# Half rows with two places, and eight kept gates, in a two-layer graph kernel

## The edit

Rows 0 to 7 are held as halves. Their first halves (columns 0 to 1023) have two places, `rows` and `firsts`; their second halves have one place. All rows from 8 on have one place, as before. The freed memory holds `kept`, eight gates of 128x512: batch 0 writes them with one more sigmoid each, and the later batches copy them to PSUM with ScalarE and have no gate matmul for these chunks. The pieces come in a new order, the second halves of rows 0 to 7 first and most of their first halves last; 12 pieces instead of 10 stand ahead of the first group. The reload of rows 12 to 15 moves from the second phase of the mix into the window's loads, and the loads of the next batch follow single pieces.

```diff
 LN_EPS = 1e-5
 LEFT_PARTS = (0, 0, 0, 1, 1, 1, 2, 2)
 RIGHT_PARTS = (0, 1, 2, 0, 1, 2, 0, 1)
-EARLY = 6
-LEAD = 10
+KEPT = (13, 16, 19, 22, 25, 28, 31, 34)
+LEAD = 12
 LAST_BETWEEN = 4
 SPREAD = (6, 7, 4, 5, 0, 8, 9, 10, 11, 12, 13, 14, 15, 1, 2, 3)
 
 
-BEHIND = (3, 2, 2, 2, 2, 2, 2, 1, 2, 1, 1, 2)
+BEHIND = (2, 2, 2, 2, 2, 2, 2, 1, 2, 1, 1, 1)
+FILL = (6, 7, 4, 5, 0, 1, 2, 3)
+FILL_FRONT = 2
 BY_ONES = 1
 SPAN = 2 * CHUNK
 IN_MIX = ((0, 1), (2,), (3,))
...
             ("free", [4, 5, 6, 7], 0, 8), ("free", [0, 1, 2, 3], 0, 4),
             diagonals(8), ("turn_y",), ("norm", 0),
-            ("rows", 1, [15, 8, 12, 13, 14]), ("free", [12, 13, 14, 15], 8, 16),
+            ("rows", 1, [15, 8, 12, 13, 14]),
             ("rows", 1, [9, 10, 11]), ("leave", 1), ("norm", 1)]
 
 
+def spread_pieces(T):
+
+    half = T // 2
+    later = [(m, h) for m in range(half, T) for h in range(2)]
+    return [(m, 1) for m in range(half)] + [(m, 0) for m in FILL[:FILL_FRONT]] + later + [(m, 0) for m in FILL[FILL_FRONT:]]
+
+
 def window_loads():
 
 
 
-    return [("free", [8, 9, 10, 11], 8, 12)]
+    def free(rows, lo, hi):
+        return [("free", rows, lo, hi)]
+
+    def behind(lo, hi):
+        return [("behind", k) for k in range(lo, hi)]
+
+    return free([8, 9, 10, 11], 8, 12) + behind(0, 10) + free([12, 13], 8, 16) + behind(10, 11) + free([14, 15], 8, 16) + behind(11, 16)
 
 
 def chunk_groups(first, alone, chunks):
...
     spread_order = list(SPREAD)
-    freed = [n for n, m in enumerate(spread_order) if m >= EARLY]
-    pieces = [(m, h) for m in spread_order for h in range(G // 2)]
+    pieces = spread_pieces(T)
+    starts = [min(n for n, (_, k) in enumerate(pieces) if k == h) for h in range(G // 2)]
+    ends = [max(n for n, (_, k) in enumerate(pieces) if k == h) for h in range(G // 2)]
+    behind_piece = [(n, m, h) for n, (m, h) in enumerate(pieces) if (m < T // 2 and h) or (m >= T // 2 and (m, 1 - h) in pieces[:n])]
     NP = len(pieces)
...
 
-    def place(row, par):
-
-        return row if row >= EARLY or par == 0 else T + row
-
-    def loads(row, b, t, n):
+    def loads(row, b, n):
 
         again = reloads[row]
-        return 16 * ((1 + again) * (b if row >= EARLY else t) + (1 if n == 1 else 1 + again))
+        return 16 * ((1 + again) * (b if row >= HALF else b // 2) + (1 if n == 1 else 1 + again))
 
...
 
-        rows = sb("rows", [P, T + EARLY, N])
+        rows = sb("rows", [P, T, N])
+        firsts = sb("firsts", [P, HALF, N // 2])
+        kept = sb("kept", [P, len(KEPT), CW])
...
+        def cell(row, par, lo, hi):
+
+            if row < HALF and par and hi <= N // 2:
+                return firsts[:, row, lo:hi]
+            return rows[:, row, lo:hi]
...
 
+        def landed(row, par):
+
+            return firsts_in[row] if row < HALF and par else adj_in[row]
+
+        def formed(b, c):
+
+            return NCH * b - len(KEPT) * max(b - 1, 0) + c + 1 - (sum(k <= c for k in KEPT) if b else 0)
+
         block = ctx.enter_context(nc.Block())
...
@@ -343,10 +383,10 @@
 
                 if not last:
                     if spread_before:
-                        sp.wait_ge(row_used, T * b)
+                        sp.wait_ge(piece_done, NP * b)
                     else:
                         sp.wait_ge(u_ready, 2)
-                    for row in range(EARLY):
+                    for row in range(HALF):
                         load_row(b + 1, t + par, 1 - par, row)
 
 
...
                 sp.wait_ge(y_ready, PHASES * b + PHASES)
-                for step in loads_behind:
+                for step in sorted([step for step in loads_behind if step[0] == "free"], key=lambda step: step[1][0] >= HALF) if last else loads_behind:
                     if step[0] == "free":
                         for row in step[1]:
                             load_again(b, par, row, step[2], step[3])
-                    elif not last:
-                        load_next(b, t, par, step[1])
+                    else:
+                        load_behind(b, t, par, step[1])
 
             def load_again(b, par, row, lo, hi):
 
-                sp.dma_start(rows[:, place(row, par), lo * P:hi * P], adj_rows[b, row][:, lo * P:hi * P]).then_inc(
-                    adj_in[place(row, par)], 16)
-
-            def load_next(b, t, par, n):
-
-                sp.wait_ge(row_used, T * b + freed[n] + 1)
-                load_row(b + 1, t + par, 1 - par, spread_order[freed[n]])
+                sp.dma_start(cell(row, par, lo * P, hi * P), adj_rows[b, row][:, lo * P:hi * P]).then_inc(landed(row, par), 16)
+
+            def load_behind(b, t, par, k):
+                n, m, h = behind_piece[k]
+                sp.wait_ge(piece_done, NP * b + n + 1)
+                if m < HALF:
+                    load_second(b + 1, m)
+                else:
+                    load_row(b + 1, t + par, 1 - par, m)
 
             def behind_the_spread(b, t, par, spread_before=True):
-                for n in range(sum(step[0] == "next" for step in loads_behind), T - EARLY):
-                    load_next(b, t, par, n)
                 if spread_before:
                     sp.wait_ge(stored, 16 * b)
                 sp.dma_start(xs[:, 1 - par], x_tiles[b + 1]).then_inc(x_in[1 - par], 16)
 
             sp.dma_start(u_in, u.rearrange("(p t) r -> p t r", p=P)).then_inc(u_in_done, 16)
-            for row in range(T):
+            for row in range(HALF):
+                load_row(0, 0, 0, row)
+            for row in range(HALF):
+                load_second(0, row)
+            for row in range(HALF, T):
                 load_row(0, 0, 0, row)
...
+                if j == HALF and g < G // 2:
+                    for i in blocks:
+                        pe.wait_ge(seconds_in[i], 16 * (b + 1))
                 if b == 0 and c - 3 in ON_POOL:
                     pe.wait_ge(flip_out, ON_POOL.index(c - 3) + 1)
                 elif since(b, c) >= 3:
...
                 last.then_inc(flip_ready, 1)
 
             def gate_chunk(b, c):
 
+                if b and c in KEPT:
+                    return
                 j, g, blocks = chunks[c]
                 w = P * len(blocks)
...
-                    pe.wait_ge(x1_ready, PHASES * b + m // HALF + 1)
-                    pe.wait_ge(adj_in[place(m, par)], loads(m, b, t, 2))
+                pe.wait_ge(x1_ready, PHASES * b + m // HALF + 1)
+                if m < HALF and h:
+                    pe.wait_ge(seconds_in[m], 16 * (b + 1))
+                else:
+                    pe.wait_ge(landed(m, par), loads(m, b, 2))
                 for q in range(2):
                     g = 2 * h + q
                     last = pe.matmul(ps_o[C * q:C * q + C, h, :], xs[:, par, m, :],
-                                     rows[:, place(m, par), g * CW:(g + 1) * CW],
-                                     start=(m == spread_order[0]), stop=(m == final), skip_group_check=True)
-                if h == G // 2 - 1:
-                    last.then_inc(row_used, 1)
+                                     cell(m, par, g * CW, (g + 1) * CW),
+                                     start=(n == starts[h]), stop=(n == ends[h]), skip_group_check=True)
+                last.then_inc(piece_done, 1)
 
...
@@ -736,15 +788,23 @@
         @block.scalar
         def _(act):
             def gate(b, c):
-                act.wait_ge(gate_ready, NCH * b + together(b, c) + 1)
-                act.activation(gated(b, c), gated(b, c), ACT.Sigmoid).then_inc(gate_done, 1)
+                w = P * len(chunks[c][2])
+                if b and c in KEPT:
+                    act.wait_ge(k_done, NCH * b + c - 2)
+                    act.wait_ge(gate_kept, KEPT.index(c) + 1)
+                    act.copy(gated(b, c), kept[:, KEPT.index(c), 0:w]).then_inc(gate_done, 1)
+                else:
+                    act.wait_ge(gate_ready, formed(b, together(b, c)))
+                    if c in KEPT:
+                        act.activation(kept[:, KEPT.index(c), 0:w], gated(b, c), ACT.Sigmoid).then_inc(gate_kept, 1)
+                    act.activation(gated(b, c), gated(b, c), ACT.Sigmoid).then_inc(gate_done, 1)
 
             def degrees(b):
                 act.wait_ge(col_ready, b + 1)
                 act.copy(sums[:, :], ps_c[:, :] if b else ps_o[:, 0, :]).then_inc(col_out, 1)
 
```

More of the change, by code:

```diff
@@ L239, in graph_layers @@
         ps_v = pb("ps_v", [P, CW])
[L242 to L249, removed]
+        spare = firsts[:, :, :].rearrange("p r n -> p (r n)")
+        u_in = spare[:, 0:T * R].rearrange("p (t r) -> p t r", r=R)
+        u_rest = spare[:, 512:512 + T * R].rearrange("p (t r) -> p t r", r=R)
+        u_rest2 = spare[:, 1024:1024 + T * R].rearrange("p (t r) -> p t r", r=R)
+        u_part = spare[:, 1536:1536 + 3 * T * R // 2].bitcast(BF16).rearrange("p (s t r) -> p s t r", s=3, r=R)
+        u_stack = spare[:, N:2 * N].bitcast(BF16).rearrange("p (e t s r) -> p e t s r", e=2, t=T, r=R)
+        def cell(row, par, lo, hi):
```

(56 more changed lines are left out.)

## What the kernel has to compute

```python
Ws = 0.5 * (W + swapaxes(W, -1, -2))          # W is adj
A = sigmoid(U @ U.T)                          # the same for all batches
K = Ws * A[None]
d = rsqrt(maximum(K.sum(axis=-1), 1e-12))
K = K * d[:, :, None] * d[:, None, :]
x = layernorm(x + w_scale * einsum('bnm,bmc->bnc', K, x))
support = einsum('bnf,fo->bno', x, weight)
x = layernorm(x + einsum('bmn,bmo->bno', adj, support) + bias)
```

## Baseline

| what | value |
|---|---|
| time, median of 3 runs | 866.06 us (864.64 to 870.96) |
| profiled execution, its time | 872.58 us |
| its span | 870.7 us |
| TensorE busy | 834.6 us (96%) |
| VectorE busy | 569.6 us (65%) |
| ScalarE busy | 317.7 us (36%) |
| GpSimd busy | 247.6 us (28%) |
| DMA, mean over the span | 261 GB/s |
| load of a full row of adj, 1024 KB, from issue to landing | 7.0 us, median of 128 |

### One profiled run, no edit

One profiled execution on the slowest core, in us unless ns is written; L12 is line 12 of the kernel. 1 busy time (PEld: TensorE's weight loads), 2 busy tenths in 40 slices (PEclk: granted clock), 3 DMA queues, 4 the chain that ended last, 5 costly groups with the idle time before them and its releaser, 6 DMA issues.

```text
span 870.7 us, 13615 instructions
## 1 busy us (share of the span) xinstructions
PE 834.6 (96%) x4904; PEld 423.1 (49%) x4904; DVE 569.6 (65%) x1548; ACT 317.7 (36%) x672; POOL 247.6 (28%) x163
## 2 busy tenths in 40 slices
PE   4899999999999999999989999999999999999996
PEld 3454445553455534555335544455445553455533
DVE  4981379646796378863778637875489646896246
ACT  4563233441334423434234332353234441444300
POOL 1520048200580007700256003740048100670000
PEclk9999999999999999999999999999999999999998
DMA  8990988659867698568965689765997759850861
GB/s 335 420 340 16 354 333 287 240 176 369 303 218 290 213 375 281 181 271 274 384 221 192 245 301 373 260 230 173 361 338 258 291 172 371 303 168 2 270 237 24
DMA packets 79841, 227.56 MB, mean 261 GB/s; under 512 B 38688, under 2 KB 38816, under 8 KB 63392
## 3 DMA queue, kind: packets, MB, share of 16 engines
q1 hardware_dynamic: 79328, 226.65, 71.8%
q10 hardware_dynamic: 448, 0.07, 0.0%
HBM read 222.50 MB, written 4.19 MB: 260 GB/s over the span
## 4 chain that ended last, share of the span: by engine, by line
PE 84%; DMA 10%; DVE 3%; SPq 1%; issue 1%; POOL 0%; ACT 0%; DVEq 0%
PE ps_a L564 24%; PE ps_o L617 21%; DMA rows<-in_adj 10%; PE ps_t L546 9%; PE ps_t L481 7%; PE ps_c L546 4%; PE ps_c L481 4%; PE ps_a L502 3%; PE ps_o L697 2%; PE ps_v L502 2%; PE ps_o L628 2%; PE ps_v L603 1%; PE ps_o L481 1%; PE ps_c L522 1%; SPq L336 1%; PE ps_c L510 1%
## 5 line engine op out<-in xcount | busy, mean ns | idle before, releaser
L454 POOL TENSOR_TENSOR shared<-shared,rows 128x1024 f32<-128x1024 f32 (+7 forms) x140 | 226.2, 1616 | 496.7 <-ACT shared L786 444.6
L617 PE MATMUL ps_o<-rows,xs 128*64 128x512 f32 x896 | 215.0, 606 | 1.3 <-issue 0.9
L740 ACT ACTIVATE ps_a<-ps_a 128x512 f32<-128x512 f32 (+2 forms) x188 | 89.4, 518 | 251.0 <-PE ps_a L502 251.0
L564 PE MATMUL ps_a<-rows,shared 128*64 128x512 f32 x640 | 176.4, 600 | 0.0
L856 DVE TENSOR_TENSOR rows<-rows,ps_t 128x512 f32<-128x512 f32 (+3 forms) x195 | 111.5, 608 | 29.3 <-PE ps_t L481 29.3
L481 PEld LDWEIGHTS ps_t<-ident,rows 128*128 128x128 f32 x669 | 73.1, 143 | 85.9 <-issue 57.8
L617 PEld LDWEIGHTS ps_o<-rows,xs 128*64 128x64 f32 x896 | 56.5, 137 | 111.4 <-issue 111.4
L867 DVE SCALAR_TENSOR_TENSOR rows<-rows,ps_a 128x512 f32<-128x512 f32 (+2 forms) x188 | 106.9, 604 | 2.2 <-ACT ps_a L740 0.8
L481 PE MATMUL ps_t<-ident,rows 128*128 128x128 f32 x669 | 98.5, 285 | 9.5 <-DMA rows<-in_adj 4.9
L564 PEld LDWEIGHTS ps_a<-rows,shared 128*64 128x64 f32 x640 | 50.1, 136 | 92.0 <-issue 85.2
L764 ACT COPY shared<-ps_t 128x512 f32<-128x512 f32 x64 | 34.5, 595 | 146.8 <-PE ps_t L546 146.8
(11 more groups left out here) (126 smaller groups left out, 846.5 us busy)
## 6 DMA issues: line engine op xcount, KB each, us to landing
rows<-in_adj SPq DMA_DIRECT2D x128, 1024.0 KB, 7.0
rows<-in_adj SPq DMA_DIRECT2D x128, 512.0 KB, 7.8
rows<-in_adj SPq DMA_DIRECT2D x64, 256.0 KB, 9.0
xs<-in_x SPq DMA_DIRECT2D x8, 512.0 KB, 6.8
out<-xs SPq DMA_DIRECT2D x7, 512.0 KB, 3.8
out<-xs SPq DMA_DIRECT2D x2, 128.0 KB, 2.1
out<-xs SPq DMA_DIRECT2D x4, 64.0 KB, 1.7
rows<-in_L_gnn_U SPq DMA_DIRECT2D x1, 128.0 KB, 2.2
```

Source lines behind the costliest of these rows:

```text
L454: pool.tensor_tensor(acc, acc, rows[:, place(j, par), lo * P:hi * P], ALU.add).then_inc(acc_step, 1)
L564: product = pe.matmul(ps_a[C * half:C * half + C, phase, :], z[:, i], moving, start=first, stop=True, skip_group_check=True)
L617: last = pe.matmul(ps_o[C * q:C * q + C, h, :], xs[:, par, m, :], rows[:, place(m, par), g * CW:(g + 1) * CW], start=(m == spread_order[0] ...
L740: act.activation(gated(b, c), gated(b, c), ACT.Sigmoid).then_inc(gate_done, 1)
```

## A guess before measuring

TensorE was taken to bound the kernel nearly everywhere, VectorE after the change. Seven windows give 12.6 us, lower-clock windows 2 more, less about 2 in batch 0 and 1 for late rows: 11.6 off 866.06, so 854.5 us (847 to 863).

## Measured

The kernel now needs 2.2% more time.

The kernel after takes 887.21 us (886.39 to 890.39, 4 runs), the kernel before 866.80 us in the same count of runs. The ratio is 1.0219, with a 95% interval of 1.0192 to 1.0246: the change made the kernel 20 us slower.

A forecast was written before the change was run, and what follows sets the result against it.

The forecast's parts named there:

- most of the waits for loads would go: TensorE before chunks in each window: most idle time goes, 1.1 us in the clean stretch, 2.8 us in the worse.
- the strongest way to the other side: Load queue: second halves and reload ahead of rows 8 to 11, each 1 us late; about 882 us; slower by over 1%: 0.07.
- two more pieces ahead delay VectorE's first add: Window start: two more pieces, 1.87 us, precede VectorE's first add; VectorE sets the pace, still 1.8 us a window saved.
- 1.7 us of TensorE in each window: Gates in each window: eight gate matmuls per batch go, at 0.43 us for two or 0.22 us for one.
- batch 0 with 2 us: Batch 0: loses about 2 us because eight more sigmoids stand in ScalarE's queue ahead of the gates.
- 2 us from the windows where the clock fell: Worse windows with their lower clock: give 2 us more gain.

The follow-up runs named there:

- the run with 27.6 us of waits: The kernel after with the reload of rows 12 to 15 (2 MB) back in the second phase of the mix: 912.64 us, ratio 1.0517.

## Review

### Why the prediction was wrong

I forecast 854.5 us (847 to 863), and it is 887.2 us. The main cause is that rows of the next batch arrive late, row 11 above all, because the new layout puts more bytes into the loads of the window: up to row 11 they come to 12 MB in place of 10, and they start at a lower rate. The change uses memory that held 2 MB of the next batch's rows for the eight kept gates, so the window has to load 12 MB of new rows in place of 10, and the reload of rows 12 to 15, another 2 MB, is issued in it and no longer in the mix. TensorE's waits for loads in the seven windows rose from 7.4 to 15.8 us, 11.4 us of them for row 11. With 2 MB less to load in each window, and nothing else changed, they fell to 7.6 us and the kernel took 877.6 us, 9.6 us less. That is about half of the loss; two more pieces ahead of the first group cost 5.4 us in the kernel before, and the rest is less sure.

Point by point:

- I said that most of the waits for loads would go, since half of each early row has a second place and row 8 comes free before the first group. This step failed: the waits in the windows doubled. I had read 12.6 us of waits for loads, but 5.2 us of them lay in batch 0, outside the seven windows. Row 8 does come free early, and its load is issued 11.7 us after the window's first piece, but in the last window its data is only there at 20.5 us, behind the reload of rows 8 to 11 and eight second halves; in the kernel before it was there at 18.5 us. Row 11 landed at 33.1 us and not at 29.0 us, and the loads that landed from the first piece up to it came to 12 MB and not 10 MB. I had looked at when a row may be loaded, and not hard enough at what stands in front of its load. With 10 pieces ahead of the first group instead of 12, the chunk of row 8 went on at the same 20.5 us; with the 2 MB reload of rows 12 to 15 issued ahead of it, it went on at 24.0 us, and the kernel took 912.6 us.
- A second thing I had not seen is that the queue ran slower at the start of the window: 322 to 353 GB/s over the first 10 us, against 404 to 411 before. With the reload of rows 12 to 15 issued in the mix again it was 402 to 406 GB/s, so the slower start comes with moving that reload. Over 10 us it is 0.7 MB less in the last window, an estimated 1.7 us of the 2.0 us by which row 8 came later there, since the loads that landed up to it came to 7 MB in both kernels.
- I had named this as the strongest way to the other side, four rows each 1 us late and 882 us, and gave slower only 7 in 100. The waits grew by 8.4 us in the windows, where I had them nearly gone. The 882 us came within 5 us of the measured time, but by luck: in the last window rows 8 to 11 landed 1.7 to 4.0 us later than before, most of this was not waited for, row 11 held most of the waits, and 5.4 us came from the pieces ahead.
- I said that two more pieces ahead delay VectorE's first add and that this is won back. The delay is 2.1 us, where I had 1.87 us. Put into the kernel before by itself it made that kernel 5.4 us slower, 872.4 us; a window without waits grew from 56.3 to 57.7 us, by 1.4 us. My account let the saved gate matmuls pay for it.
- I took the kept gates for 1.7 us of TensorE in each window, 12 us in all. Without them the kernel took 889.6 us, so by the medians they gave 2.4 us; the ranges of the two kernels overlap, so this is not clear of noise. While TensorE waits for row 8 or row 11, a matmul less ahead of the wait makes the wait longer: the waits in the windows are 11.6 us without kept gates and 15.8 us with them.
- I charged batch 0 with 2 us, for eight second sigmoids. It lost 1.2 us, and without the sigmoids it lost 1.1 us. The size was near and the reason wrong: the loss came with the halves. There TensorE waited once for 7.1 us, for row 8, with all chunks of rows 0 to 7 done. Row 8 landed at 29.4 us, behind sixteen half rows, where it had landed at 28.5 us behind eight full ones, and every multiply from its group on came 1.1 to 1.6 us later. From 2 to 7 us of the run the queue moved 236 GB/s, where it had moved 330 GB/s before. That the smaller loads are the reason was not tried.
- I counted on 2 us from the windows where the clock fell. This was not won: in the profiled executions the clock fell in one window of seven before and in two after, each with a mean granted clock of 0.97. In batch 0 of the kernel after it was 0.50 from 28 to 32 us too, behind the wait for row 8.

The sum by measured steps: 5.4 us for the two pieces, 17.1 us for the halves with the orders of pieces and loads, and 2.4 us back from the kept gates, comes to about 20 us, which is the loss. Of the 17.1 us, 9.6 us go with 2 MB in the window (measured with the kept gates in), and 1.1 us are in batch 0. The rest, about 6 us, may be the waits for row 11 that remained with 2 MB less, 7.1 us in all, behind the reload of rows 12 to 15. This share was only argued, and its size is unsure: in the profiled executions the windows with 2 MB less sum to 407.2 us, only 1.8 us more than those of the kernel before with 12 pieces ahead, and 13.9 us less than those of the kernel after. Placing that reload elsewhere without bringing it ahead of row 8 was not tried. What the kept gates are worth when every row is on time is open too, since no run with them had such a window.

### What to carry to other kernels

For each load on the way to a busy engine, write down three times: when its place is free, when its turn comes in the queue by the bytes ahead of it, and when it is wanted. An earlier free place is worth nothing while the second time is the later one. Memory that holds the next batch's data takes its bytes out of the most crowded stretch. Here 2 MB less in each of seven windows gave 9.6 us, 1.4 us a window, though 2 MB take 5.0 us at 420 GB/s: only the part that TensorE had waited for comes back. A saved matmul ahead of a wait is worth little, here 2.4 us by the medians for 12 us of matmuls. Moving a transfer out of a crowded stretch helps only if it doesn't then stand in front of the first row that is wanted.

### What the runs showed of the hardware

A wait of some microseconds costs more than itself. In the run that issued the reload of rows 12 to 15 in the mix again TensorE stood still for 3.92 us; in the last 2.03 us of this the granted clock was 0.52, and 0.50 for the 2.36 us behind it, the lower level (1.2 GHz) of the two. Eight matmuls that take 1.94 us took 3.19 us. The kernel after has this as well, with a wait of 2.78 us (timeline of TensorE, and stretches of 3 us around it, the granted clock third from the end):

```profile
565.41 0.66 PE L528 MATMUL ps_c<-ident,rows 128*128 128x128 f32 x4 [2.78 <-DMA rows<-in_adj]
```

```profile
563.05:566.05 3.00, 0.64 (x5) 0.58 (x6) 0.44 (x1) 0.00 (x0) 0.69 (x2) 1.00 0.95 388
566.05:569.05 3.00, 3.00 (x11) 0.69 (x8) 2.38 (x7) 1.55 (x3) 1.57 (x1) 0.61 0.24 98
```

The fall comes here behind the wait, when TensorE is busy again. This window is the longest of the seven, 63.3 us. The Trainium skill, "TensorE: Matmul & The Clock Gate", section "Part 1: The HAM clock gate", says that the throttled state is the default and that activity releases it, with two levels of clock. The rows of the first run agree: 0.52 while TensorE stood still, 0.50 behind it, and 1.00 again from 793.00 to 796.00 us, after TensorE had been busy without a gap. With 2 MB less in each window and 12 pieces ahead no wait in a window was over 1.3 us, and every window kept 1.00. Over the span the mean granted clock was 0.966 in the run with 27.6 us of waits of 3.6 to 4.3 us, 0.988 in the kernel after and 0.996 in the kernel before with 12 pieces ahead, whose windows hardly waited.

The queue did not run at one rate either. In the kernel after it moved 267 GB/s from 746.30 to 748.30 and 292 GB/s up to 750.30, while the 256 KB reloads of rows 8 to 11 and the first second halves were under way, and 420 GB/s when more loads had piled up; the share of busy time of the DMA engines read 0.75 and 0.97 meanwhile. In the run with that reload issued in the mix, which has 2 MB more in the queue there, the same part of the window ran at 397 to 418 GB/s. So the dip goes when more is queued; what limits the rate inside it was not tried. A share near 1 is no sign of the full rate.
